# Transposing the rows of x in the linear layers: VectorE blocks and sixteen DMAs a batch instead of TensorE

**Profiler page.** One profiled execution on the slowest core, in us unless ns is written; L12 is line 12 of the kernel. 1 busy time (PEld: TensorE's weight loads), 2 busy tenths in 40 slices (PEclk: granted clock), 3 DMA queues, 4 the chain that ended last, 5 costly groups with the idle time before them and its releaser, 6 DMA issues. The chain is left out here.

```text
span 1891.8 us, 29857 instructions
## 1 busy us (share of the span) xinstructions
PE 1814.7 (96%) x11527; PEld 1599.2 (85%) x11527; DVE 1376.1 (73%) x1785; ACT 873.0 (46%) x969; POOL 531.3 (28%) x258
## 2 busy tenths in 40 slices
PE   5999999999999799998999999999999999979999
PEld 4788888888888578887999999999999999968887
DVE  5789989998998665555677777777778777673332
ACT  4665656565656320003555555555555555431000
POOL 2333343334333200001333333333333333110000
PEclk9999999999999899999999999999999999989999
DMA  7000000000001100000000000000000000300111
GB/s 274 12 12 11 22 11 11 11 22 11 11 11 36 77 12 0 0 0 1 23 12 12 11 11 11 11 11 11 11 11 11 11 11 0 112 11 38 46 46 49
DMA packets 17432, 48.09 MB, mean 25 GB/s; under 512 B 2672, under 2 KB 5872, under 8 KB 17392
## 3 DMA queue, kind: packets, MB, share of 16 engines
q1 hardware_dynamic: 17392, 47.54, 7.0%
HBM read 39.15 MB, written 8.39 MB: 25 GB/s over the span
## 5 line engine op out<-in xcount | busy, mean ns | idle before, releaser
L39 PE MATMUL acc<-x_v_h,x_pt_h 128*128 128x258 f32 x1024 | 298.2, 291 | 0.0
L41 PE MATMUL acc<-x_v_h,x_pt_l 128*128 128x258 f32 x1024 | 289.2, 282 | 0.0
L40 PE MATMUL acc<-x_v_l,x_pt_h 128*128 128x258 f32 x1024 | 289.0, 282 | 0.0
L1342 ACT ACTIVATE x_pt_h<-turn 128x1024 fp32r<-128x1024 f32 x128 | 131.5, 1027 | 233.9 <-PE turn L1201 233.7
L39 PE MATMUL work<-f_wt_h,f_xt_h 128*128 128x512 f32 x512 | 202.6, 396 | 5.4 <-DVE f_wt_l L1029 5.4
L41 PE MATMUL work<-f_wt_h,f_xt_l 128*128 128x512 f32 x512 | 200.1, 391 | 0.0
L40 PE MATMUL work<-f_wt_l,f_xt_h 128*128 128x512 f32 x512 | 199.8, 390 | 0.0
L40 PEld LDWEIGHTS acc<-x_v_l,x_pt_h 128*128 128x128 f32 x1024 | 194.4, 190 | 2.0
L39 PEld LDWEIGHTS acc<-x_v_h,x_pt_h 128*128 128x128 f32 x1024 | 193.6, 189 | 2.0
L41 PEld LDWEIGHTS acc<-x_v_h,x_pt_l 128*128 128x128 f32 x1024 | 193.5, 189 | 0.0
L1336 ACT ACTIVATE x_p<-work,x_smax 128x1024 f32<-128x1024 f32 x128 | 142.6, 1114 | 97.1 <-DVE x_smax L1425 97.1
(11 more groups left out here) (232 smaller groups left out, 4301.7 us busy)
## 6 DMA issues: line engine op xcount, KB each, us to landing
stage<-in_ctx SPq DMA_DIRECT2D x32, 512.0 KB, 3.2
X<-in_x SPq DMA_DIRECT2D x16, 512.0 KB, 11.6
w_rows<-in_L_ffn_W SPq DMA_DIRECT2D x16, 512.0 KB, 7.2
out<-X SPq DMA_DIRECT2D x16, 512.0 KB, 2.6
lora_a<-in_L_ffn_A SPq DMA_DIRECT2D x1, 1024.0 KB, 16.2
f_gbias<-in_L_ffn_bias SPq DMA_DIRECT2D x2, 512.0 KB, 4.1
lora_b<-in_L_ffn_lora_B SPq DMA_DIRECT2D x1, 512.0 KB, 4.2
lora_a<-in_L_ffn_lora_A SPq DMA_DIRECT2D x1, 512.0 KB, 5.0
```

The costliest lines, as they stand in the source:

```text
L39: eng.matmul(out, lh, rh, start=first, stop=False)
L40: eng.matmul(out, lh, rl, start=False, stop=False)
L41: return eng.matmul(out, ll, rh, start=False, stop=last)
L1342: act.activation(pt[t % 2][0][:].rearrange("p t n -> p (t n)"), flat(turn_ps[:]), ACT.Copy).then_inc(S["pt_head"], 1)
```

**Old kernel.**

| what | value |
|---|---|
| device time, median of 3 runs | 1894.26 us (1893.37 to 1895.65) |
| the profiled execution's span | 1891.8 us |
| TensorE matmul busy | 1814.7 us (96%), 11527 instructions |
| VectorE busy | 1376.1 us (73%), 1785 instructions |
| ScalarE busy | 873.0 us (46%), 969 instructions |
| granted TensorE clock, mean | 0.990 |
| linear part of layer 0, batches | about 688.8 to 877 us of the span |
| linear part of layer 1, batches | about 1698.2 us to the end |
| from one batch's update of `X` to the next in layer 0 | 11.77 us (712.85 to 724.62) |
| ScalarE's copy of the transposed rows, one | 1028 ns (128 x 1024) |
| store `out<-X`, 512 KB, issue to landing | 2.6 us (median of 16) |

**Reference program.**

```python
x = x + tanh(g_xattn[0]) * L0_xattn(layernorm(x), ctx, ctx, ...)
x = x + tanh(g_ffn[0])   * L0_ffn(layernorm(x), W, bias, A, Bf, coeffs, scales)
x = x + tanh(g_xattn[1]) * L1_xattn(layernorm(x), ctx, ctx, ctx, ...)
x = x + tanh(g_ffn[1])   * L1_ffn(layernorm(x), lora_A, lora_B, W, bias, lora_weights)

def L_ffn(x, W, bias, A, B, w):       # W: 1024 x 1024, low rank part of rank 256 or 128
    base = einsum('bsd,od->bso', x, W) + bias
    xa   = einsum('bsd,erd->ebsr', x, A)
    return base + einsum('ebsr,eor,e->bso', xa, B, w)
```

**Patch.** For batches 1 to 15 of both linear parts, TensorE's transposes are gone. VectorE transposes `xn` within blocks of 32 x 32 into a buffer in SBUF (`blocks`), and SyncE moves the blocks to their partitions (`moved`) with sixteen DMAs of 32 partitions x 256 elements (32 KB each). ScalarE's head and VectorE's tail then read `moved` instead of PSUM. `blocks` and `moved` exist twice each, in the memory of the weight rows. Batch 0 stays on TensorE. VectorE's work on batch 1 moves ahead of the last weight tail.

```diff
+            def move_blocks(b, par):
+                wait(sp, S["blocks_turned"], b)
+                wait(sp, S["xt_tail"], b - 1)
+                wait(sp, S["blocks_moved"], 256 * (b - 1))
+                quarter = lambda q, n: slice(n * q, n * q + n)
+                for q in range(4):
+                    for r in range(4):
+                        sp.dma_start(moved[par][quarter(r, 32), quarter(q, 256)],
+                                     blocks[par][quarter(q, 32), quarter(r, 256)]).then_inc(S["blocks_moved"], 16)
+
+            def body(b, par, first, left):           # SyncE
+                if left >= 2:
+                    if first:
+                        move_blocks(1, 1)
+                    move_blocks(b + 2, par)
+                if layer == 1:
                     wait(sp, S["x_new"], b + 1)
                     sp.dma_start(env["out"][b], X[:, b, :]).then_inc(S["stored"], 16)
...
             def body(b, par, first, last):           # TensorE
-                if not last and not first:
-                    turn(b + 1)
-
                 wait(pe, S["xt_tail"], b + 1)
...
-                    if first and j == NT // 2:
-                        turn(1)
...
+            def head(b, par):                        # ScalarE
+                wait(act, S["blocks_moved"], 256 * b)
+                wait(act, S["mm"], b - 1)
+                act.activation(xt[par][0][:].rearrange("p k (a j) -> p k a j", a=4), by_tile(moved[par]),
                                ACT.Copy).then_inc(S["xt_head"], 1)
...
+            def turn_blocks(b, par):                 # VectorE
+                wait(dve, S["xn_done"], b + 1)
+                if isinstance(b, int) and b < 3:
+                    dve.wait_ge(S["w_turned"], NT)
+                else:
+                    wait(dve, S["blocks_moved"], 256 * (b - 2))
+                dve.transpose(by_tile(blocks[par]), xn[:]).then_inc(S["blocks_turned"], 1)
+
+            def tail(b, par):
                 wait(dve, S["xt_head"], b + 1)
+                dve.tensor_tensor(xt[par][1][:].rearrange("p k (a j) -> p k a j", a=4), by_tile(moved[par]),
+                                  f32(xt[par][0][:]).rearrange("p k (a j) -> p k a j", a=4), ALU.subtract).then_inc(
                     S["xt_tail"], 1)

             def body(b, par, first, left):
                 if left >= 1:
                     tail(b + 1, 1 - par)
                 if left >= 2:
                     norm_x(b + 2)
+                    turn_blocks(b + 2, par)
...
+            norm_x(1)
+            turn_blocks(1, 1)
             tail_w(NT - 1)
-            norm_x(1)
             paired(dve, body, NB, outside=3)
```

More of the change, by code:

```diff
@@ L895, in ffn @@
                  "w_head w_tail bias_done var_eps root rstd_done x_turned x_head x_tail "
-                 "xn_done x_biased turned xt_head xt_tail mm x_new row_stats row_aggr row_kept pair_clear stored")
+                 "xn_done x_biased turned blocks_turned blocks_moved xt_head xt_tail mm x_new row_stats row_aggr row_kept "
+                 "pair_clear stored")
         S = {n: sem(n) for n in names.split()}
+        blocks, moved = env["turned_x"], env["moved_x"]
+        by_tile = lambda t: t[:].rearrange("p (a k j) -> p k a j", a=4, j=32)
         block = c.enter_context(nc.Block())
@@ L903, in _ @@
             sp.dma_start(gbias[:], bias.unsqueeze(0).broadcast_to([P, N])).then_inc(S["bias_loaded"], 16)
-            if layer == 1:
-                def body(b, par, first, last):
+            def move_blocks(b, par):
[13 more added lines that the diff above has]
+                if layer == 1:
                     wait(sp, S["x_new"], b + 1)
                     sp.dma_start(env["out"][b], X[:, b, :]).then_inc(S["stored"], 16)
-                paired(sp, body, NB)
+            for b in range(NB):
+                body(b, b % 2, b == 0, NB - 1 - b)
+            if layer == 1:
                 sp.wait_ge(S["stored"], 16 * NB)
@@ L934, in turn_w, with turn @@
                 mm.then_inc(S["w_turned"], 1)
-            def turn(b, slot=turn_ps):
-                wait(pe, S["xn_done"], b + 1)
-                wait(pe, S["xt_tail"], b)
+            def turn(slot):
+                pe.wait_ge(S["xn_done"], 1)
                 for i in range(NT):
@@ L960, in _ @@
                     pe.wait_ge(S["w_sum"], NT - 1)
-                    turn(0, work_ps[0])
+                    turn(work_ps[0])
                 turn_w(j - 1)
@@ L991, in _, with first_head @@
                 act.activation(x_wts[0][:], x_ps, ACT.Copy).then_inc(S["x_head"], 1)
-            def head(b, par, slot=turn_ps):
-                wait(act, S["turned"], b + 1)
-                act.activation(xt[par][0][:].rearrange("p t n -> p (t n)"), slot[:].rearrange("p a n -> p (a n)"),
+            def first_head(slot):
+                act.wait_ge(S["turned"], 1)
+                act.activation(xt[0][0][:].rearrange("p t n -> p (t n)"), slot[:].rearrange("p a n -> p (a n)"),
+                               ACT.Copy).then_inc(S["xt_head"], 1)
+            def head(b, par):
+                wait(act, S["blocks_moved"], 256 * b)
+                wait(act, S["mm"], b - 1)
+                act.activation(xt[par][0][:].rearrange("p k (a j) -> p k a j", a=4), by_tile(moved[par]),
                                ACT.Copy).then_inc(S["xt_head"], 1)
@@ L1003, in _ @@
                 if j == NT - 2:
-                    head(0, 0, work_ps[0])
+                    first_head(work_ps[0])
                 if j == 1:
@@ L1032, in norm_x @@
             def norm_x(b):
-                wait(dve, S["turned"], b)
+                if isinstance(b, int) and b == 1:
+                    dve.wait_ge(S["turned"], 1)
                 dve.tensor_scalar(xn[:], X[:, b, :], mv[:, b, 0:1], st[:, 0, bass.ds(b, 1)],
@@ L1037, in norm_x, with first_tail @@
                 dve.tensor_tensor(X[:, b, :], X[:, b, :], gbias[:], ALU.add).then_inc(S["x_biased"], 1)
-            def tail(b, par, slot=turn_ps):
+            def turn_blocks(b, par):
[5 more added lines that the diff above has]
+                dve.transpose(by_tile(blocks[par]), xn[:]).then_inc(S["blocks_turned"], 1)
+            def first_tail(slot):
+                dve.wait_ge(S["xt_head"], 1)
+                dve.tensor_tensor(xt[0][1][:].rearrange("p t n -> p (t n)"), slot[:].rearrange("p a n -> p (a n)"),
+                                  f32(xt[0][0][:]).rearrange("p t n -> p (t n)"), ALU.subtract).then_inc(
+                    S["xt_tail"], 1)
+            def tail(b, par):
                 wait(dve, S["xt_head"], b + 1)
-                dve.tensor_tensor(xt[par][1][:].rearrange("p t n -> p (t n)"), slot[:].rearrange("p a n -> p (a n)"),
-                                  f32(xt[par][0][:]).rearrange("p t n -> p (t n)"), ALU.subtract).then_inc(
+                dve.tensor_tensor(xt[par][1][:].rearrange("p k (a j) -> p k a j", a=4), by_tile(moved[par]),
+                                  f32(xt[par][0][:]).rearrange("p k (a j) -> p k a j", a=4), ALU.subtract).then_inc(
                     S["xt_tail"], 1)
@@ L1068, in _ @@
                 if j == NT - 1:
-                    tail(0, 0, work_ps[0])
+                    first_tail(work_ps[0])
                 tail_w(j - 1)
@@ L1551, in flamingo_gated_kernel @@
                         for i in range(8)]
+        env["turned_x"], env["moved_x"] = ([over(nc, f"{n}{i}", [P, N], F32, nc.sbuf_base - 4 * N * (N // P - at - i))
+                                            for i in range(2)] for n, at in (("turned_x", 4), ("moved_x", 2)))
         env["lora_b"], env["lora_a"] = sb("lora_b", [P, 2, N]), sb("lora_a", [P, 2, N])
```

**Forecast.** The prediction took the serial ring, not TensorE, to set the pace: 2 x (47 + 3 - 1) = 98 us, taken as 96 us for a shorter landing, giving 1990 us, range 1950 to 2020.

**Outcome.** New time over old: 1.0799, so slower.

| what | before | after |
|---|---|---|
| device time, median | 1894.78 us | 2047.25 us (2046.69 to 2048.07) |
| ratio, 95% interval | | 1.0799 [1.0784, 1.0814] |
| span of the profiled execution | 1891.8 us | 2045.1 us (its time: 2046.87 us) |
| TensorE matmuls busy, number | 1814.7 us, 11527 | 1847.4 us, 11287 |
| mean granted TensorE clock | 0.990 | 0.960 |

The kernel is 8% slower; the forecast was 1990 us. TensorE executes 240 instructions fewer and yet ends 153 us later.

What follows compares the result with a forecast made beforehand.

Steps and rivals of the forecast that it cites:

- TensorE gets 25 us back: Both linear stages: removing the transposes, 0.8 us a batch, from 15 of 16 batches in each layer frees about 25 us.
- The ring sets the pace, at 15.1 us a turn: Linear parts: the serial VectorE-SyncE-ScalarE chain outlasts 11.0 us of matmuls, adding 3.3 us for each of 14 batches, 47 us a layer.
- the term of the issues: Within a turn on SyncE: one small DMA every 0.475 us, the last of sixteen issued 7.1 us after the first.
- The landing: Within a turn: the last of sixteen DMAs lands some 2.6 us after its issue, as the stores do.
- a shorter landing: End of the sum: landing taken a little shorter between two parts of SBUF, lowering 98 us to 96 us.
- A block transpose costs 1.2 us: VectorE's pass within a turn: about 1.2 us, estimated from passes of the same size.
- The start costs 3.1 us a layer: Before the first matmul: normalising, bias add and block transpose of batch 1 precede the last weight tail, 3.1 us a layer.
- The first turn gives back 1 us a layer: Start of each layer's linear part: the first turn gives back about 1 us, subtracted from the layer's loss.
- The other side: Linear parts: fast moves keep a turn under 11.0 us; 25 us fall away against 6 at the starts, 1875 us; faster: 0.05.

**Why the direction was right and the size too small.**

**What made the kernel slower.** The change replaced eight transposes that stood in TensorE's stream by a serial ring: tail of a batch, normalising, bias add and block transpose of the next (VectorE), sixteen DMA issues (SyncE), landing, copy (ScalarE), tail. A turn took 16.80 us, where TensorE needs 10.9 us of matmuls and a whole batch took 11.77 us before. With 14 turns in each of two layers that is 141 of the 153 us between the profiled spans. The main cause is the row of sixteen issues, 10.0 us of the turn, standing in series with everything else: with four DMAs for the same bytes (the blocks not crossing partitions) the kernel took 1877.32 us against 2047.25, and with all sixteen, but with VectorE normalising and transposing the next batch before it takes a tail, so that the issues start earlier, 1889.99.

**TensorE gets 25 us back: right.** With four DMAs a batch, which TensorE never waits for, and VectorE's work on batch 1 put back behind the last weight tail, each layer took 13.5 us less from first to last matmul than in the kernel before, 27 in all. The forecast had read 0.8 us a batch; the 0.1 us by which the first matmul behind the transposes was late came on top.

**The ring sets the pace, at 15.1 us a turn: the mechanism right, the time 1.7 us short.** This is the step that failed, and inside it the term of the issues. The forecast took 0.475 us an issue from loads of small weights out of HBM. In SBUF-to-SBUF moves an issue came every 0.63 us, which makes 9.4 us from first to last and not 7.1. With HBM as the source of the same sixteen DMAs it was 0.46 us and the kernel took 1967.76 us; with half the bytes a move it stayed at 0.63 us and 2045.62 us. The forecast had the right queue but took its price from another kind of transfer. The landing was read too long, 2.6 us after the 512 KB stores, where 1.86 were measured, and this hid a third of the error. VectorE's passes, ScalarE's copy and the semaphores between them were 0.1 us longer than forecast. Over 28 turns the 1.7 us are 47 of the 57 us missing between 1990 and 2047.25; 2 more were taken off the sum for a shorter landing.

**A block transpose costs 1.2 us: right.** It took 1.24 us, 1.16 to the next pass. "VectorE: DVE Perf Modes" of the Trainium skill says under "The three transpose paths" that VectorE transposes blocks of 32 x 32 only, not a whole 128 x 128 tile. No run here tests that limit. What the kernel does because of it is in the trace: 480 DMAs for 30 tiles, and they, not the transpose, cost the time.

**The start costs 3.1 us a layer: right in what it named, but incomplete.** VectorE's passes for batch 1 stood ahead of the last weight tail, and TensorE waited 6.1 and 5.5 us for that tail, before 3.0 and 2.5. The forecast left out the clock. After the longer wait the first matmuls of layer 0 started 0.43 us apart instead of 0.23. In the kernel with four DMAs, putting these passes back behind the weight tail gave 10.4 us, of which 6.1 are waits and 3.0 the clock.

**The first turn gives back 1 us a layer: wrong, and with it the ends.** The layers lengthened by 4.1 and 2.3 us more than 14 turns explain, not by 1 us less. The first batch did lose its transposes, but its first 11 matmuls ran at the lower clock: it took 13.3 us in layer 0, before 12.7, and 11.0 in the kernel with four DMAs where it started at the higher clock. The last batch took 2.8 and 2.9 us longer in the two layers, with 13 matmuls some 0.43 us apart; in layer 1 they stood behind a wait of 5.6 us. That makes about 2 x 4 = 8 us of what was missing.

**The other side**, 1875 us if a turn of the ring stayed under the matmuls' 11.0 us, came out near when the ring was made that short: with four DMAs a batch the kernel took 1877.32 us. Two errors nearly cancel in that agreement: about 27 us fell away where 25 were forecast, and the starts cost 9, clock included, where 6 were. With all sixteen DMAs two kernels came near: with VectorE turning a batch further ahead a batch took 11.35 us, the sixteen issues and the landing that SyncE waits for, and the kernel took 1889.99 us, 0.3% less than before; with eight issues on ScalarE's queue the turn was 12.05 us and the kernel took 1903.77, 0.45% more than before. "DMA: Bandwidth & Descriptors" of the Trainium skill, under "Rules for kernel authors", says that spreading DMAs over several engines saves only the sequencers' issue time. The runs agree, and here that time was the longest part of the ring: it went from 10.0 to 5.0 us, and the turn from 16.8 to 12.05.

**What to carry to other kernels.**

Count the DMAs that stand in a dependent chain and multiply by the issue time of their own kind, not of loads elsewhere; here the number of issues made the time and the bytes did not. Write down the order of each engine and close the ring from batch to batch before asking what an idle engine could take over: VectorE was 27% idle, and one turn through three engines was still too long. Where the issues can't be fewer, let them start before the work that they don't depend on; that reorder alone won back 157 us here.

**What the runs showed of the hardware that was not expected.**

- An issue's duration on SyncE's queue depends on what goes ahead of it. The same store of 512 KB took 0.34 us to issue alone, 0.42 behind loads from HBM and 0.58 behind moves within SBUF. In a row, moves within SBUF came every 0.63 to 0.64 us, whether of 16, 32 or 128 KB, and loads from HBM of the same shape as the 32 KB moves every 0.46.
- Sixteen 32 KB moves a batch landed 1.9 us after their issue (median of 480). That is near the fixed cost of about 2 us that the Trainium skill's "DMA: Bandwidth & Descriptors" gives under "Anatomy of one DMA", there for DMAs issued by GpSimd.
- Two queues issued moves at the same time at 0.59 and 0.62 us each, hardly slower than one alone.
- Waits of 5.5 to 6.1 us ahead of a matmul were followed by about 5 us at the lower clock level (1.2 GHz). After the wait of 2.98 us in layer 0 the clock had stayed up; after one of 2.46 us, at the start of layer 1 in the kernel before, the first six matmuls ran at the lower level too. Within the ring, matmuls behind waits of 3.31 and 3.33 us stayed at the higher level, and 13 behind one of 3.08 us ran at the lower. The length of the one wait doesn't settle it.
